# The sums of h of the down phase on GpSimd instead of VectorE, with three small reorderings

## What was changed

Four parts. (1) `h_sums` moves from VectorE to GpSimd for blocks 1 to 15; block 0's stay on VectorE. GpSimd begins after the last gate and up iteration, and waits for each block's load. (2) In the last tiles of attention the sums of y on VectorE come directly behind the row maximum and the projections' subtractions, ahead of `normalise` and `attended`. (3) The last eight transposed pieces of y are issued two at a time behind the first four stores of h, not ahead of them. (4) The fourth column block of y is first used one iteration later.

```diff
-ITS = ([(0, 0), (0, 1), (1, 0), (1, 1), (2, 0), (2, 1), (0, 2), (0, 3), (1, 2), (1, 3), (2, 2), (2, 3)]
+ITS = ([(0, 0), (0, 1), (1, 0), (1, 1), (2, 0), (2, 1), (0, 2), (1, 2), (0, 3), (2, 2), (1, 3), (2, 3)]
...
+        def h_ready(blk, n):
+            if blk == 0:
+                e.wait_ge(dve_hs, n)
+            else:
+                e.wait_ge(pool_hs, 5 * (blk - 1) + n)
...  (TensorE, down: each wait of this kind)
-            e.wait_ge(dve_hs, 5 * blk + 1)
+            h_ready(blk, 1)
...  (VectorE, attention)
-            if LAG + 1 <= u <= GSTEPS:
-                normalise(u - LAG - 1)
-            if u >= LAG:
-                attended(u - LAG)
-            if u >= GSTEPS:
-                statistics(u - LAG)
-                normalise(u - LAG)
             if u == NU - 5:
                 y_sum(0, 0)
                 y_sum(0, 1)
...
             if u == NU - 2:
                 y_sum(1, 3)
                 y_sum(1, 4)
+            if LAG + 1 <= u <= GSTEPS:
+                normalise(u - LAG - 1)
+            if u >= LAG:
+                attended(u - LAG)
+            if u >= GSTEPS:
+                statistics(u - LAG)
+                normalise(u - LAG)
...  (VectorE, down)
-            if 1 <= blk < NBLK - 1:
-                h_sums(blk + 1, (0, 1))
...
-            if blk + 1 < NBLK:
-                h_sums(blk + 1, (2, 3, 4) if blk else range(5))
...  (GpSimd, at its end)
+        def h_sums(blk, ops):
+            h, (h0, h1, h2) = hb[blk % 3], hs[blk % 3]
+            a11, a21, a12, a22 = h[:, 0:12, 0:P], h[:, 0:12, P:256], h[:, 12:24, 0:P], h[:, 12:24, P:256]
+            for op in ops:
+                if op == 0:
+                    e.wait_ge(hb_in[blk % 3], 16 * (blk // 3 + 1))
+                    if blk >= 3:
+                        e.wait_ge(pe_dn, (blk - 3) * D_MM + 5)
+                    e.tensor_tensor(h0[:], a11, a22, ALU.add).then_inc(pool_hs, 1)
+                elif op == 1:
+                    e.tensor_tensor(h1[:], a11, a12, ALU.add).then_inc(pool_hs, 1)
+                elif op == 2:
+                    e.tensor_tensor(h2[:], a21, a22, ALU.add).then_inc(pool_hs, 1)
+                elif op == 3:
+                    e.tensor_tensor(a12, a22, a12, ALU.subtract).then_inc(pool_hs, 1)
+                else:
+                    e.tensor_tensor(a21, a11, a21, ALU.subtract).then_inc(pool_hs, 1)
+
+        e.wait_ge(pe_gu, NIT * G_MM)
+        e.wait_ge(dve_g, NIT * G_DVE)
+        for sl in range(3):
+            e.wait_ge(h_out[sl], h_stores(NIT - NTP, sl))
+        for blk in range(1, NBLK):
+            h_sums(blk, range(5))
...  (SyncE)
-        for r in range(y_pieces(NU - 1)[1], 28):
+        for r in range(y_pieces(NU - 1)[1], 24):
             y_piece(r)
         store_y(NU - 3)
         store_y(NU - 2)
         e.wait_ge(pe_att, NU)
-        for r in range(28, NU - 1):
-            y_piece(r)
         store_y(NU - 1)
-        y_piece(NU - 1)
...
         for it in range(NIT):
             store_h(it)
+            if it < 4:
+                y_piece(24 + 2 * it)
+                y_piece(25 + 2 * it)
```

More of the change, by code:

```diff
@@ L234, in build_program @@
     dve_hs = sem("dve_hs")
+    pool_hs = sem("pool_hs")
     pool_const = sem("pool_const")
@@ L515, in down @@
                 e.wait_ge(dve_g, (NIT - 1) * G_DVE + 7)
-            e.wait_ge(dve_hs, 5 * blk + 1)
+            h_ready(blk, 1)
             product(r, h0, wds0, True)
             e.wait_ge(act_d, blk + 1)
-            e.wait_ge(dve_hs, 5 * blk + 2)
+            h_ready(blk, 2)
             product(p, h1, wd22, False)
             e.wait_ge(dve_d, M + 1)
-            e.wait_ge(dve_hs, 5 * blk + 3)
+            h_ready(blk, 3)
             product(q, h2, wd11, False)
             e.wait_ge(dve_d, M + 5)
-            e.wait_ge(dve_hs, 5 * blk + 4)
+            h_ready(blk, 4)
             product(p, h[:, 12:24, 0:P], wds21, False)
             e.wait_ge(dve_d, M + 6)
-            e.wait_ge(dve_hs, 5 * blk + 5)
+            h_ready(blk, 5)
             product(q, h[:, 0:12, P:256], wds12, False)
```

## The computation

```python
q = x @ Wq;  k = x @ Wk;  v = x @ Wv                  # x: 16 sequences of 2048 x 1024
scores = where(causal, q @ k.T, -inf)
attn = softmax(scores / 32)
x = layernorm(x + (attn @ v) @ Wo)                    # called y below
gate = y @ (w_gate / 127).T;  up = y @ (w_up / 127).T # 3072 hidden
h = silu(gate) * up
out = layernorm(y + h @ (w_down / 127).T)
```

## Baseline

| | before |
|---|---|
| time, median of 3 runs | 1398.29 us |
| the profiled execution | 1404.52 us, span 1402.9 us on core 7 |
| spans of the other cores | 1388.3 to 1396.2 us |
| busy: TensorE / VectorE / ScalarE / GpSimd | 97% / 67% / 24% / 17% |
| granted TensorE clock, cores | 0.992 to 0.998 of full speed |
| loads of h blocks (1536 KB), median to landing | 7.8 us |
| start of the down phase's matmuls | 1104.1 us |

### Profiler output for the unedited kernel

How to read it: one execution, slowest core, us unless ns; L and a number is a source line. 1 busy time by engine, 2 the same in 40 slices (tenths; PEclk the granted TensorE clock), 3 DMA queues, 4 the chain that set the end, 5 groups by cost and what they waited for, 6 DMA issues and landing times.

```text
span 1402.9 us, 21022 instructions; the slowest of 8 cores (1388.3 to 1402.9 us)
## 1 busy us (share of the span) xinstructions
PE 1366.2 (97%) x6848; PEld 665.6 (47%) x6848; DVE 935.0 (67%) x1453; ACT 336.7 (24%) x547; POOL 235.3 (17%) x279
## 2 busy tenths in 40 slices
PE   6999999999999899799999999999999999999997
PEld 2476555565564344344444444444444444444443
DVE  0466655446656865567778778777777777777775
ACT  1132222222221122222322332232332122222221
POOL 5004422225411326910000000000000000000000
PEclk9999999999999999899999999999999999999999
DMA  9943945368897999333252545354346955555552
GB/s 142 167 98 67 183 125 116 97 125 177 182 166 154 189 114 138 108 75 75 79 139 87 155 105 141 103 145 115 68 143 179 316 210 208 199 200 198 202 195 75
DMA packets 144329, 202.18 MB, mean 144 GB/s; under 512 B 74976, under 2 KB 110304, under 8 KB 141152
## 3 DMA queue, kind: packets, MB, share of 16 engines
q1 hardware_dynamic: 126944, 145.77, 37.6%
q0 software_dynamic: 17280, 55.06, 21.7%
HBM read 141.03 MB, written 78.12 MB: 156 GB/s over the span
## 4 chain that ended last, share of the span: by engine, by line
PE 89%; SPq 4%; DVE 2%; DMA 2%; issue 1%; POOL 1%; ACT 1%; DVEq 0%; ACTq 0%; POOLq 0%
PE PS L424 38%; PE PS L496 19%; PE PS L371 8%; PE PS L284 7%; PE PS L292 7%; PE PS L395 7%; SPq L1113 4%; PE PS L275 4%; DMA wk<-wkt 1%; DVE stats L626 0%; DMA ydram<-xr 0%; DVE nmax L793 0%; DMA hdram<-hst 0%; ACT E L580 0%; POOL wq L973 0%
## 5 line engine op out<-in xcount | busy, mean ns | idle before, releaser
L371 PE MATMUL PS<-xT,qT 128*128 128x512 bf16 (+3 forms) x640 | 127.4, 352 | 5.0 <-ACT E L580 5.0
L395 PE MATMUL PS<-v,ET 128*128 128x512 bf16 x544 | 122.3, 379 | 0.0
L424 PE MATMUL PS<-ys,wa 128*128 128x512 bf16 x384 | 99.4, 382 | 10.9 <-DVE hst L848 10.9
L424 PE MATMUL PS<-ys,wb 128*128 128x512 bf16 x384 | 99.4, 382 | 0.0
L424 PE MATMUL PS<-ra,ws 128*128 128x512 bf16 x384 | 98.5, 379 | 0.2 <-DVE tmp L834 0.2
L424 PE MATMUL PS<-rb,wa 128*128 128x512 bf16 x384 | 98.7, 379 | 0.0
L424 PE MATMUL PS<-ra,wb 128*128 128x512 bf16 x384 | 98.5, 379 | 0.0
L424 PE MATMUL PS<-rb,ws 128*128 128x512 bf16 x384 | 98.5, 379 | 0.0
L793 DVE TENSOR_REDUCE nmax<-PS 128x1 f32<-128x128 f32 (+15 forms) x32 | 41.3, 1291 | 84.0 <-PE PS L371 84.0
L848 DVE TENSOR_TENSOR hst<-PS,tmp 128x512 bf16<-128x512 f32 x48 | 33.2, 692 | 90.8 <-PE PS L424 76.4
L424 PE MATMUL PS<-ys,ws 128*128 128x512 bf16 x384 | 90.7, 379 | 0.0
(11 more groups left out here) (156 smaller groups left out, 2154.6 us busy)
## 6 DMA issues: line engine op xcount, KB each, us to landing
hdram<-hst SPq DMA_DIRECT2D x48, 512.0 KB, 3.1
hb<-hdram SPq DMA_DIRECT2D x16, 1536.0 KB, 7.8
xr<-x SPq DMA_DIRECT2D x32, 512.0 KB, 4.5
ydram<-xr SPq DMA_DIRECT2D x32, 512.0 KB, 5.0
xd<-ydram SPq DMA_DIRECT2D x32, 512.0 KB, 8.2
out<-xd SPq DMA_DIRECT2D x31, 512.0 KB, 2.9
wdx<-wst POOLq DMA_DIRECT2D x12, 896.0 KB, 4.1
xT<-xt POOLq DMA_DIRECT2D x8, 1024.0 KB, 29.9
```

Of the source, the lines that this page charges most:

```text
L371: mm = e.matmul(bank(c, w), q[:, dc, j * P:(j + 1) * P], xT[(4 * s + c) % NXT][:, dc, 0:w], start=dc == 0, stop=dc == ND - 1)
L395: mm = e.matmul(bank(b0 + h), ET[et_buf(u)][:, k, :], V[(s * NT + k) % NV][:, h * 512:(h + 1) * 512], start=k == 0, stop=k == t)
L424: mm = e.matmul(out, w[:, dc, :], y[:, dc, :], start=start and dc == 0, stop=dc == 3, skip_group_check=not start)
```

## Timing with the edit

The edit cost 0.54% of the run time.

The changed kernel is 0.54% slower: its time is 1.0054 times that of the kernel before, 95% interval 1.0031 to 1.0077, and the median of its executions is 1404.92 us. The profiled execution took 1398.01 us, its slowest core 1396.4 us. It is the shortest of the changed kernel's executions, and the one profiled before, 1404.52 us, is longer than the median there, so these two times don't show the slowdown; the phases do.

A forecast was written before the change was run, and what follows sets the result against it. TensorE was taken to bound the kernel. The reorderings alone give about 1383 us; 30 us lost at the down phase's start (27 waiting, 3 at the low clock) make about 1412 us, 1% slower, range 1381 to 1422.

The forecast's parts named there:

- the sums buy nothing, and GpSimd keeps up: Down phase: sums hide behind TensorE on VectorE; on GpSimd five take 15.4 us, within a block's 18.1 us.
- VectorE's operations on two SBUF tiles would wait for GpSimd: Down phase: line 923 and the one behind it wait for GpSimd's sums, delaying line 927, which frees the sixth product.
- the first blocks would lose 27 us, and 3 more at the low clock: Down phase start: GpSimd never pauses from about 1114 to 1160 us; block 1's line 923 waits, costing some 27 us plus 3.
- later blocks would be just in time: Later down blocks: a burst of five GpSimd sums ends about 1.6 us after line 923 is due, just in time.
- The rival that was named, a turn between two sums: Down phase: VectorE gets turns; first blocks lose 1 to 2 us each, about 1388 us; faster by over 0.5%: 0.34.
- the reorderings bring the time to 1383 us: Before the gate phase: removing waits of 10.9 and 5.0 us, some 3 us low-clock matmuls beside, alone gives about 1383 us.

## Afterwards

### Why the prediction was right in direction and wrong in its two sizes

The main cause of the slowdown is that GpSimd's sums of h make two VectorE operations of each down block wait, those that scale the running sum and add it to the residual, both read from SBUF; TensorE's sixth product waits behind them. That cost 8 to 13 us of the down phase on every core (277.9 to 278.0 us before, 285.9 to 291.3 us after). With the running sum read from PSUM in the same two operations, and GpSimd working as before, the down phase took 276.9 us on all cores and the time fell from 1.0054 times the kernel before (interval 1.0031 to 1.0077) to 0.9981 times (0.9940 to 1.0022). With the sums put back on VectorE it was 0.9981 times as well (0.9948 to 1.0014). With the sums moved and nothing else changed it was 1.0036 times.

- **That the sums buy nothing, and GpSimd keeps up: right.** A sum of 128x1536 was priced at 3.1 us; unhindered ones took 3.08 to 3.10 us. TensorE waited for no sum.
- **That VectorE's operations on two SBUF tiles would wait for GpSimd: right.** They took up to 3.6 us in place of 0.69 us. The Trainium skill, "SBUF — State Buffer", section "Who interferes with whom", says that a VectorE instruction with two SBUF inputs contends with a GpSimd instruction that reads SBUF, and that one with at most one, outside the two-port modes, doesn't. The traces agree with both: 3.56 us with the operand in SBUF, 0.69 us with it in PSUM, in the middle of a GpSimd sum each time.
- **That the first blocks would lose 27 us, and 3 more at the low clock: the 27 us failed.** The forecast had VectorE wait until GpSimd's queue of sums ran dry, near 1160 us, from one bf16 addition that had waited through two sums. The queue did form: on core 5 GpSimd summed without a pause from 1099.0 to 1147.0 us. But VectorE got its turn behind each single sum. Block 1's two operations took 3.56 and 3.57 us, and TensorE's longest wait in the down phase was 3.9 us, on any core. The 3 us at the lower clock did come, on three of eight cores: after a wait of 3.8 to 3.9 us, 24 matmuls took 7.8 to 8.2 us there in place of 5.3 us.
- **That later blocks would be just in time: wrong too.** TensorE waited 10 times on core 0, 12.3 us in all. There the second of the two operations took 3.6 us in blocks 1 to 4, and from block 2 to block 5 the blocks were 19.2 us apart in place of 18.1. The rival that was named, a turn between two sums, had the right mechanism; its price, 1 to 2 us for each of the first blocks, was too low, because two operations stand in a row, each may wait for a whole sum, and later blocks pay too. Its total, 1388 us, also counted the full 15 us of gain.
- **That the reorderings bring the time to 1383 us: too much.** They do remove the wait for the store of h (10.9 us on the slowest core of the profile before) and for the exponential (5.0 us), and all cores of the changed kernel reach the gate phase 6 to 9 us earlier. But the time is that of the slowest core, and the forecast had no term for other late cores. With the reorderings alone half of the cores took up to 1384 us, as forecast, yet the kernel took 0.9981 times the time before, some 3 us less, which is not clear of noise (0.9948 to 1.0014). In every execution some core was late; in the profiled one three of eight cores waited 4.5 to 7.9 us for the first gate sum, behind the load of the last tile's x.

The forecast was 1412 us, the measured median 1404.92 us. The two sizes, 15 us of gain and 30 us of loss, were both too large, and their errors partly cancelled: what the slowest core kept of the reorderings was about 3 us, and the down phase took 8 to 13 us back. The mechanism of the loss was right, but direction and number were in part luck: had the reorderings brought their 15 us, the measured loss of 8 to 13 us would have left the kernel 2 to 7 us faster.

### What to carry to other kernels

Before work moves to GpSimd because it looks idle, list the VectorE operations that will run beside it and count their SBUF inputs. Here those with two waited for the GpSimd operation that was under way, and because the operation that frees an accumulation bank stood behind them, the matmuls waited too. One operand left in PSUM removed that cost without touching GpSimd. With a time set by the slowest of eight cores, a wait removed on all of them is worth only as much as the next irregular wait allows: look at every core's waits and not at one.

### What the runs showed of the hardware

- VectorE and GpSimd took turns by operation: with sums queued on GpSimd without a pause, the f32 operation on two SBUF tiles ran behind the first sum, and GpSimd's next sum took 3.53 us, about 0.45 us more than the others. In the kernel before, a bf16 addition of two SBUF tiles of 128x2048 had waited through two GpSimd sums in a row, 5.46 us in place of 1.22 us. Why one kind gets its turn and the other doesn't was not settled.
- Two tiles from SBUF aren't the only case: in attention a tensor_scalar of 128x1024 f32, with one tile from SBUF, took 0.81 us alone and up to 1.78 us beside GpSimd sums (core 5 of the changed kernel).
- Operations with one element per partition didn't wait: the tensor_scalar of the row shift (128x1, from SBUF) took 0.21 us in each of 32 cases on core 5, sums of h beside it or not.
- Sums on GpSimd that hindered nothing cost TensorE nothing: with the PSUM operand the down phase was 276.9 us long, 1.1 us shorter than with the sums on VectorE (278.0 us).
